# Attention's output projection by tokens, and the next stage's turns and gates behind the last product

## The diff under test

Three things are done. First, `leave` makes the projection by tokens: a tile of 128 tokens of `y_sb` is stationary and 128 columns of the weight stream, 8 products for each of 4 tiles, 32 in place of 8; the result is token by feature, so ACT's copy to `wo_T`, the four turns and the tensor `wo_T` go. Second, the last block's projection is cut in halves: tiles 0 and 2 (the first 128 tokens of each sequence) are projected before `turn(34)` and before `turn(35)`, tiles 1 and 3 behind the last `mix`; DVE adds each half and takes the moments of the first half early. Third, the entry's turns and gates of blocks 0 to 2 move from attention and rwkv to the start of `moe_pe`, each block with a bank of its own, and `warm(22)` becomes `warm(4)` behind them; ACT's copies move likewise, and in rwkv `entry_norm(2)` moves behind `squares(3, 2)`.

```diff
...
             ("mix_w", [P, 2, 1024], F32), ("cv_w", [P, 512], F32))
-        xa_h, xa_l, kd, vd, k_sb, v_sb, y_sb, scores, probs, probsT, q_sb, rowmax, rowsum, rowinv, wo_T = shared_place(
+        xa_h, xa_l, kd, vd, k_sb, v_sb, y_sb, scores, probs, probsT, q_sb, rowmax, rowsum, rowinv = shared_place(
             ("xa_hi", [P, BC], R32), ("xa_lo", [P, BC], R32),
...
             ("q_sb", [P, 2, 2 * QB, 2, 4, QW], F32), 
-            ("rowmax", [P, 2, 8], F32), ("rowsum", [P, 2, 8], F32), ("rowinv", [P, 4, 8], F32), ("wo_T", [P, BC], F32))
+            ("rowmax", [P, 2, 8], F32), ("rowsum", [P, 2, 8], F32), ("rowinv", [P, 4, 8], F32))
...
             if early(n):
-                return banks[0] if order[n - 1][1] == "rwkv" else banks[6]
+                return banks[(0, 1, 6, 3)[b]] if order[n - 1][1] == "rwkv" else banks[b]
             return TRS[b % 2]
...
             moments(v, st, "_in", lambda t: x_tok[:, TPB * b + t, :], OUT_SLOT + b)
+        def half_moments(odd):
+            b, slot = NBLK - 1, OUT_SLOT + NBLK - 1
+            for t in range(odd, TPB, 2):
+                ins = nc.vector.bn_stats(stats[:, slot, t, :], x_tok[:, TPB * b + t, :])
+            link(ins)
+            for t in range(odd, TPB, 2):
+                ins = nc.vector.bn_aggr(meanvar[:, slot, t, :], stats[:, slot, t, :])
+            return ins
+        def last_moments(v, n, st):
+            b, slot = NBLK - 1, OUT_SLOT + NBLK - 1
+            v.wait_ge(x_done(n - 1), x_at(n - 1, b + 1))
+            link(half_moments(1))
+            nc.vector.tensor_scalar_add(var_eps[:, slot, :], meanvar[:, slot, :, 1], EPS).then_inc(
+                sem(st + "_in_var"), 1)
...
             pe.wait_ge(sem(st + "_in_norm"), st.at("_in_norm", b + 1))
-            if early(n):
-                if b:
-                    pe.wait_ge(sem(st + "_xT_sb"), st.at("_xT_sb", b))
-            elif b >= 2:
+            if b >= 2 and not early(n):
                 pe.wait_ge(sem(st + "_xT_sb"), st.at("_xT_sb", b - 1))
...
                 entry_norm(act, n, st, 0)
-            for b in own_blocks(n):
-                if b + 2 < NBLK:
+            for b in range(NBLK):
+                if b + 2 < NBLK and not early(n):
                     entry_norm(act, n, st, b + 1)
...
-            warm(22 if early(n) else 5 if n else 16)
+            if early(n):
+                for b in range(NBLK - 1):
+                    entry_turn(pe, n, st, b)
+                for b in range(NBLK - 1):
+                    entry_gates(pe, n, st, b)
+            warm(4 if early(n) else 5 if n else 16)
             entry_turn(pe, n, st, own_blocks(n)[0])
...
-            if early(n):
+            if early(n) and order[n - 1][1] == "attn":
+                last_moments(v, n, st)
+            elif early(n):
                 enter_moments(NBLK - 1)
...
                 if q == 0 and i:
-                    act.wait_ge(sem(st + "_wo_T"), st.at("_wo_T", i))
+                    act.wait_ge(sem(st + "_wo"), i)
                 act.activation(y_sb[:, :, :, q * QW:(q + 1) * QW].rearrange("p s j w -> p (s j) w"),
...
                     sem(st + "_y_read"), 1)
-            def leave(i):
-                act.wait_ge(sem(st + "_wo_T"), st.at("_wo_T", i + 1))
-                act.activation(wo_T[:, :], banks[7][:, :], ACT.Copy).then_inc(sem(st + "_wo_T_read"), 1)
...
                         turned(u - 2)
-                    if q == 3 and i:
-                        leave(i - 1)
                     if u >= 3:
...
                     if leads(n) and i + 1 == NBLK:
-                        if q in (4, 6, 8):
-                            entry_copy(act, n + 1, order[n + 1][0], (4, 6, 8).index(q))
                         if q in (2, 3, 6):
...
             mixed(PAIRS - 1)
-            leave(NBLK - 1)
...
+            def out_rows(bank, t):
+                for j in range(8):
+                    ins = nc.tensor.matmul(bank[:, t * P:(t + 1) * P], y_sb[:, t // 2, j, t % 2 * P:(t % 2 + 1) * P],
+                                           wo_raw[:, j * P:(j + 1) * P], start=j == 0, stop=j == 7)
+                return ins
             def leave(i):
...
                     pe.wait_ge(x_done(n), x_at(n, i))
-                for j in range(8):
-                    ins = nc.tensor.matmul(banks[7][:, :], wo_raw[:, j * P:(j + 1) * P],
-                                           y_sb[:, :, j, 0:T], start=j == 0, stop=j == 7)
-                ins.then_inc(sem(st + "_wo_T"), 1)
-                pe.wait_ge(sem(st + "_wo_T_read"), st.at("_wo_T_read", i + 1))
                 for t in range(TPB):
-                    ins = nc.tensor.transpose(banks[7][:, t * P:(t + 1) * P], wo_T[:, t * P:(t + 1) * P], ident[:, :])
+                    ins = out_rows(banks[7], t)
                 ins.then_inc(sem(st + "_wo"), 1)
+            def leave_half(t):
+                if t % 2:
+                    pe.wait_ge(sem(st + "_y_read"), st.at("_y_read", PAIRS))
+                else:
+                    pe.wait_ge(sem(st + "_y_read"), st.at("_y_read", PAIRS - QB + P // QW + 1))
+                    pe.wait_ge(x_done(n), x_at(n, NBLK - 1))
+                ins = out_rows(banks[6] if t % 2 else banks[7], t)
+                if t >= 2:
+                    ins.then_inc(sem(st + "_wo"), 1)
...
                         mix(u - 3)
-                    if leads(n) and i + 1 == NBLK:
-                        if q in (5, 7):
-                            entry_gates(pe, n + 1, order[n + 1][0], (5, 7).index(q))
-                        if q in (3, 5, 7):
-                            entry_turn(pe, n + 1, order[n + 1][0], (3, 5, 7).index(q))
+            leave_half(0)
             turn(PAIRS - 2)
             mix(PAIRS - 3)
-            if leads(n):
-                entry_gates(pe, n + 1, order[n + 1][0], NBLK - 2)
+            leave_half(2)
             turn(PAIRS - 1)
...
             mix(PAIRS - 1)
-            leave(NBLK - 1)
+            leave_half(1)
+            leave_half(3)
...
             def leave(i):
-                v.wait_ge(sem(st + "_wo"), st.at("_wo", i + 1))
+                v.wait_ge(sem(st + "_wo"), i + 1)
                 xb = x_tok[:, TPB * i:TPB * (i + 1), :]
...
                                         ALU.add).then_inc(x_done(n), 1)
+            def leave_half(odd):
+                v.wait_ge(sem(st + "_wo"), NBLK + odd)
+                xb = x_tok[:, TPB * (NBLK - 1):NT, :].rearrange("p (s h) d -> p s h d", h=2)[:, :, odd, :]
+                ins = nc.vector.tensor_tensor(xb, xb, (banks[6] if odd else banks[7])[:, :].rearrange(
+                    "p (s h d) -> p s h d", h=2, d=D)[:, :, odd, :], ALU.add)
+                if odd:
+                    ins.then_inc(x_done(n), 1)
+                else:
+                    link(ins)
+                    if leads(n):
+                        link(half_moments(0))
...
             sums(PAIRS - 1)
-            leave(NBLK - 1)
+            leave_half(0)
+            leave_half(1)
...
             out_gate(3)
-            if leads(n):
-                entry_copy(act, n + 1, order[n + 1][0], 0)
-                entry_norm(act, n + 1, order[n + 1][0], 2)
             squares(3, 2)
             if leads(n):
-                entry_copy(act, n + 1, order[n + 1][0], 1)
+                entry_norm(act, n + 1, order[n + 1][0], 2)
             squares(3, 3)
-            if leads(n):
-                entry_copy(act, n + 1, order[n + 1][0], 2)
...
                     back(b + 1)
-                elif leads(n):
-                    entry_turn(pe, n + 1, order[n + 1][0], 0)
                 down(b, 0)
                 up(b, 2)
-                if b + 1 == NBLK and leads(n):
-                    entry_gates(pe, n + 1, order[n + 1][0], 0)
-                    entry_turn(pe, n + 1, order[n + 1][0], 1)
                 down(b, 1)
...
                     second(b + 1)
-                elif leads(n):
-                    entry_gates(pe, n + 1, order[n + 1][0], 1)
-                    entry_turn(pe, n + 1, order[n + 1][0], 2)
                 down(b, 2)
                 down(b, 3)
-            if leads(n):
-                entry_gates(pe, n + 1, order[n + 1][0], 2)
...
```

## The computation

```python
x = x + 0.5 * L0_ffn(layernorm(x))    # gated experts, 8 experts, top 2        stage 0, "glu"
x = x + L0_attn(layernorm(x))         # 16 heads of 64, 4 kv heads, window 32  stage 1, "attn"
x = x + 0.5 * L0_ffn(layernorm(x))    #                                        stage 2, "glu"
x = x + 0.5 * L1_ffn(layernorm(x))    # plain experts, 8 experts, top 2        stage 3, "mlp"
x = x + L1_attn(x)                    # rwkv: scans over time, channel mix     stage 4, "rwkv"
x = x + 0.5 * L1_ffn(layernorm(x))    #                                        stage 5, "mlp"
```

## Where the time went without the edit

| | |
|---|---|
| time, median of 3 runs | 965.13 us (965.09 to 965.87) |
| the profiled execution's own time | 975.8 us |
| its span, first to last instruction | 974.0 us |
| PE busy in it | 837.0 us, 86% |
| mean granted TensorE clock in it | 0.926 of full speed |

### Profiler output for the unedited kernel

One profiled execution on the slowest core, in us unless ns is written; L12 is line 12 of the kernel. 1 busy time (PEld: TensorE's weight loads), 2 busy tenths in 40 slices (PEclk: granted clock), 3 DMA queues, 4 the chain that ended last, 5 costly groups with the idle time before them and its releaser, 6 DMA issues.

```text
span 974.0 us, 18964 instructions
## 1 busy us (share of the span) xinstructions
PE 837.0 (86%) x6094; PEld 750.2 (77%) x6094; DVE 481.4 (49%) x1479; ACT 518.2 (53%) x1475; POOL 424.4 (44%) x443
## 2 busy tenths in 40 slices
PE   6899998768979887889999899999465989999965
PEld 6799998657767766789999788998432657889955
DVE  5556553668484852435555373211298853611114
ACT  3166667235353544026666653778357735267672
POOL 3277733112131321047753215777476231077772
PEclk9899998889898996989999999999777989899997
DMA  6489994254505000059999336995200001469924
GB/s 174 175 268 278 355 290 144 89 142 96 128 14 139 4 22 11 13 192 320 305 316 296 124 105 204 317 306 176 98 0 1 1 1 37 159 195 308 280 107 130
DMA packets 60081, 153.88 MB, mean 158 GB/s; under 512 B 10506, under 2 KB 28883, under 8 KB 59984
## 3 DMA queue, kind: packets, MB, share of 16 engines
q1 hardware_dynamic: 50000, 134.03, 42.4%
q0 software_dynamic: 9984, 18.65, 7.2%
HBM read 134.21 MB, written 20.25 MB: 159 GB/s over the span
## 4 chain that ended last, share of the span: by engine, by line
PE 66%; DVE 16%; POOL 7%; issue 5%; DMA 3%; ACT 2%; SPq 0%; POOLq 0%; ACTq 0%; DVEq 0%
PE bank L734 7%; PE bank L736 7%; PE bank L798 7%; PE bank L790 7%; PE bank L744 7%; PE bank L668 4%; PE bank L1253 3%; PE bank L533 2%; POOL y_rows L459 2%; PE bank L709 2%; PE bank L1243 2%; PE bank L1216 2%; DVE rowmax L1349 1%; POOL xin L1447 1%; PE bank L526 1%
## 5 line engine op out<-in xcount | busy, mean ns | idle before, releaser
L452 POOL DMA_INDIRECT xg<-xn_rows,gidx x156 | 148.5, 952 | 148.1 <-DVE gidx L946 101.8
L459 POOL DMA_INDIRECT y_rows<-yo,sidx x156 | 153.6, 985 | 97.9 <-DVE yo L972 64.8
L966 DVE SCALAR_TENSOR_TENSOR hid<-bank,weights,act_ring 128x128 f32<-128x128 f32 x312 | 109.3, 350 | 115.9 <-ACT act_ring L604 114.8
L604 ACT ACTIVATE act_ring<-bank,weights 128x128 f32<-128x128 f32 x312 | 114.7, 368 | 77.4 <-DVE hid L966 41.6
L734 PE MATMUL bank<-xt,weights 128*128 128x128 f32 x624 | 123.4, 280 | 3.4 <-issue 2.7
L790 PE MATMUL bank<-xt,weights 128*128 128x128 f32 x624 | 120.6, 277 | 3.6 <-issue 2.0
L736 PE MATMUL bank<-xt,weights 128*128 128x128 f32 x624 | 122.8, 279 | 0.0
L744 PE MATMUL bank<-hid,weights 128*128 128x128 f32 x624 | 121.0, 276 | 0.0
L798 PE MATMUL bank<-hid,weights 128*128 128x128 f32 x624 | 119.8, 277 | 0.0
L972 DVE COPY yo<-bank 128x128 f32<-128x128 f32 x156 | 44.6, 286 | 146.0 <-PE bank L805 136.8
L734 PEld LDWEIGHTS bank<-xt,weights 128*128 128x128 f32 x624 | 96.7, 196 | 4.2 <-issue 3.0
(11 more groups left out here) (246 smaller groups left out, 1616.9 us busy)
## 6 DMA issues: line engine op xcount, KB each, us to landing
weights<-glu_pack SPq DMA_DIRECT2D x78, 772.5 KB
weights<-mlp_pack SPq DMA_DIRECT2D x78, 514.5 KB
v_sb<-v_rows SPq DMA_DIRECT2D x48, 180.0 KB, 6.4
y_in<-y_rows SPq DMA_DIRECT2D x32, 256.0 KB, 5.3
xn_rows<-diag SPq DMA_DIRECT2D x16, 256.0 KB, 2.4
v_rows<-vd SPq DMA_DIRECT2D x16, 256.0 KB, 2.7
xg<-xn_rows,gidx POOLq DMA_INDIRECT x156
y_rows<-yo,sidx POOLq DMA_INDIRECT x156
```

The lines of the kernel that those rows point to most:

```text
L452: pool.indirect_dma_start(out=xg[:, j, :], out_offset=None, in_=xn_dram.ap()[:, :], in_offset=bass.IndirectOffsetOnAxis(ap=gidx[:, j:j + 1 ...
L459: pool.indirect_dma_start(out=y_dram.ap()[0:2 * NT * P, :], out_offset=bass.IndirectOffsetOnAxis(ap=sidx[:, j:j + 1], axis=0), in_=yo[:, j ...
L604: act.activation(act_ring[:, k % 4, :], banks[k % 4][:, 0:TS], m.func, bias=weight(m, j, m.bias_act + c, 1)).then_inc(sem(st + "_act"), 1)
L966: nc.vector.scalar_tensor_tensor(hid[:, k % 4, :], banks[k % 4][:, TS:2 * TS], weight(m, j, m.bias_lin + c, 1), act_ring[:, k % 4, :], ALU ...
```

## Forecast, written ahead of the run

PE, on the ending chain for 66% of the span, was taken as the bound. Attention -13.7, rwkv's end -2.7 and the entries' clock +3.0 gave -13.4 us, from 965.13 to 951.7 us; range 946.5 to 960.5.

## On the chip

Run time went down by 1.3%.

The changed kernel took 958.12 us, median of 4 runs (952.97 to 959.14), beside 965.50 (965.09 to 972.81) for the kernel before; the ratio is 0.9871, with a 95% interval from 0.9822 to 0.9920. The forecast was 951.7 us, 946.5 to 960.5. Single executions of one kernel spread over 1% and more, so the later runs matter for the size: over all 92 executions of the kernel before that this study has (958.6 to 1011.9 us), the median is 970.6, over all 10 of the changed kernel 958.1, a difference of 12.5 us. The ratios here leave out executions more than 1.5% above the fastest of the same kernel, the medians keep them, so the two can differ by a few us. The forecast difference was 13.4.

What follows compares the result with a forecast made beforehand.

Steps and rivals of the forecast that it cites:

- Projections of blocks 0 to 2: Attention, first projection product to next mix: 8.23 us becomes 7.14, -1.09 each, -3.3 us for three.
- (D): Rival: weight loads of 0.188 us set the projection's pace, making the kernel slower, +3.2 us, 968.3 us; chance 0.05.
- The entry out of attention, and the last block up to the last score: Attention's last block: entry turns and gates leave the chain, 0.44 + 1.84 + 1.53 = -3.8 us in all.
- the clock's 1.2: Attention's last block: PE idles ahead of `turn(32)`, the clock falls earlier, `turn(32)` and `mix(31)` go slower, +1.2 us.
- Halves and clock: Attention's end: second half +1.8, shorter projection behind the last mix -6.3, turns and mixes at full clock -3.3 us.
- (B): Rival: clock stays at half through attention's end; only -3.4 us, 961.7 us; chance 0.13.
- Stage 2's entry: PE's turns, gates and warming take 4.9 us as before: 0 at full clock, +1.5 us for a likely clock fall.
- (A): Rival: clock stays up at both entries and ahead of `turn(32)`; -17.6 us, 947.5 us; chance 0.20.
- rwkv's end: Last `down` 2.1 us earlier, block 3's turn 5.2 us behind it: -2.7 us, plus 1.5 for the entry's clock.
- `last_norm` and not PE releasing the turn: Stage 5's entry: DVE's normalising, 5.2 us against PE's 4.6, was to release block 3's turn.
- what follows is covered by 5 us of routing on DVE: Both entries: a clock fall costs at most +2.7 us each, since work behind the gates is hidden by routing.
- (E): Rival: attention's gain is given back at the next fixed wait; 958 us if half is; chance 0.06.

Runs made afterwards that it cites:

- e1: The kernel before with the projection by tokens alone, block 3 whole behind the last mix, entries where they were: 963.4 us, ratio 0.9952.
- e9: The kernel before with only stage 2's entry moved out of attention to behind the last projection, rwkv untouched: 962.3 us, ratio 0.9931.
- e3: The changed kernel with rwkv's part undone, stage 5's entry back among rwkv's last products with 22 warming products behind: 957.2 us, ratio 0.9873.
- e10: The kernel before, unchanged, run and profiled a third time: 971.8 us.
- e0: The kernel before, unchanged, run again for a second profile and more times: 971.7 us.
- e11: Second run of e1, the kernel before with the projection by tokens alone: 963.9 us, ratio 0.9965.

## Looking back

### Why the prediction was right, step by step

**Projections of blocks 0 to 2: right.** 7.14 us forecast, 7.16 measured, with no copy behind; (D) is wrong (e1).

**The entry out of attention, and the last block up to the last score.** The stretch from the first projection to the last score lost 5.4 us, and those two steps gave 5.6 for it (3.3, 0.44, 1.84) less the clock's 1.2. That term is the step of this part that failed: the fall came at 363.8, behind `turn(32)` and `mix(31)`, which took 0.62 and 0.89 us as before, and the last score took 1.71 us as before. It cost nothing new.

**Halves and clock: right in sum.** From last score to last mix -3.2; forecast was +1.8 for the second half, -1.5 for the gates and -3.3 for the clock. The first half cost 0.2 us: it ended at 369.65, POOL's product for `turn(34)` at 369.44. (B) is wrong. But the reason given, that the dense halves bring the clock back, is not what happened: it was back at 367.2, before the first half began at 367.69 (timeline), and it did not fall again as it had before the change. The halves aren't needed for that either: e1 has none and no fall behind the last score, e9 neither halves nor tokens and a short one. Here the size was right and the reason was not.

**Stage 2's entry: right.** From last mix to logits 4.8 us less, and -6.3 + 1.5 was forecast. The projection's end gave -6.2, the entry +1.4. DVE ended 3.8 us behind the last projection (3.5 forecast), PE reached the turn after 5.9 (4.9 at full clock, and more if the clock fell). It fell, in both profiles of this kernel; in e3 it did not, so for this entry (A) would have held in that execution.

**rwkv's end: the first half right, the worth wrong.** The last `down` came 2.0 us earlier, as worked out, and for the reason given: ACT made `entry_norm(2)` until 801.08 and the relu followed (800.98 in the timeline). Block 3's turn began 5.7 us behind it, where 5.2 were forecast. DVE's normalising did end 5.2 us behind it (808.70), but PE, with its warming at half clock, was the later one (809.17); the forecast's sign, `last_norm` and not PE releasing the turn, did not come. The step that failed is the bound on the clock there: "what follows is covered by 5 us of routing on DVE". It was not. The shared layer's 8 instructions took 6.18 us at half clock in place of 3.68, PE came late to the offsets (DVE idled 2.3 us for them), and the table began 1.9 us later. So behind the last `down` the way to the table was 3.0 us longer than before, 1.1 at the logits and 1.9 behind, where the forecast had -0.6 + 1.5 = +0.9. rwkv's part of the change, forecast at -2.7 + 1.5, came to +1.0 at the table's first product and to about 0 at its last (against two of the three profiles of before; e10 is about 3 us shorter there), and e3 without it has the same median.

**The sum.** -13.4 forecast, -12.5 in the medians of all executions, -12.4 (7.7 to 17.2) by the ratio on 965.5. In part that is luck, since two misses of about 1 us cancel: up to stage 2's logits the forecast was -13.7 + 1.5 = -12.2 and the profiles show -13.3, in rwkv it was -1.2 and they show about 0. The profiles, at -16.8 in the mean, hold a further part that no step had: stage 2's routing and tiles take 146.4 us in place of 150.7. In the first profile of before the first tiles ran at half clock (0.50 from 427.5 to 434.3), in e10 too (426.5 to 433.3), in e0 not, and e0 is the shortest of the three; in the changed kernel's they did not (1.00 from 411.6 to 420). All variants with the projection by tokens have 145.6 to 148.0, e9 without it 149.8; whether this is a consequence or comes from when the clock falls was not tested.

**The level.** 951.7 is 6.4 us below the median measured, most of it because three executions near 965 were taken for the kernel's level, and 92 give 970.6. Of the two entries, stage 2's cost 13.0 - 11.6 = 1.4 us (against e3), as the forecast's 1.5; stage 5's cost 3.0 - (-0.6) = 3.6 up to the table's first product, beyond the bounds of 0 to 2.7, because half of it lies behind the logits, where no term stood. For (E), that half is given back at a fixed wait, the profiles show no sign: from stage 2's logits to rwkv's first `down` they are shorter, not longer.

### What to carry to other kernels

When a chain passes through a stretch at half clock, a change of order there can be worth more than the length of what it moves, and when two changes each end that stretch, its worth must be counted once. Useful work in the place of warming products must be watched for the clock: turns and products of 8 columns filled the time here, the clock fell in 6 of 8 such entries, and at stage 5 most of the price was paid behind the entry, in the next long products. Where single executions spread over 1%, three of them don't give the level from which to forecast.

### What the runs showed of the hardware

In float32, 64 instructions of 128 columns, each with its own LDWEIGHTS, took 7.16 us, 0.112 each, the same as 44 that load the identity each time (4.91 us), though e1 shows each load of the projection with 0.186 to 0.192 us. The Trainium skill (TensorE: Matmul & The Clock Gate, Part 3: The mechanism) has in one place loads overlap running products only where the row group differs; this pace contradicts that, and the measurement decides. The same section also names a background buffer for the weights as a case in which a load goes ahead; the pace agrees with that.

At half clock the same kinds of instructions took about twice as long: 4 turns 0.87 us in place of 0.45, block 3's 8 gate instructions 1.87 in place of 1.07.

The place at which the clock falls repeated to 0.2 us relative to the work at attention's end over three executions of the kernel before. It did not repeat in e1 and e11, which are one kernel, nor at stage 2's entry in e3 and the changed kernel, which have the same instructions up to there. PE idling 2.3 us was followed by a fall in the kernel before, and not in e1, so the length of an idle stretch alone did not decide.
